# Scattering normalised rows into expert order, in a fused attention and mixture-of-experts kernel

### What is the reference?

```python
h = einsum('bhid,oi,od->bho', x, weighted_sum, weight)      # 4 x 512 x 256
h = concatenate([h, txt], axis=1)                           # 4 x 1024 x 256
h = h + attn(layernorm(h))       # 16 heads of 16, 4 key/value heads, causal, ternary weights
xf = layernorm(h)                # 4096 rows
shared = gelu(xf @ Wfc_s + bfc_s) @ Wproj_s + bproj_s       # 256 -> 1024 -> 256
p, i = top_k(softmax(xf @ Wr), 2); p = p / sum(p)
routed = sum over the two chosen e: p_e * (gelu(xf @ Wfc[e] + bfc[e]) @ Wproj[e] + bproj[e])
out = h + shared + routed
```

### What does the change do?

The 1 KB normalised row itself is scattered from SBUF, twice, to its places in xs_d, which holds for each expert N + 256 rows. Routed tiles are then plain loads of 256 rows in sequence. Tiles are laid over an expert's rows in another way at its end (x_start), and the positions of the outputs follow. The slot table, its token loads, the index copies (in the output gathers too) and the 78 row gathers are gone. The tile of rows after the first norm of the projection (hl_r) and after the second (hl_n) have buffers of their own, and the second waits for the scatters of the half before. The 32 late pieces are loaded in groups of 2 to 4 in place of 6 or 7, with row loads between them. The first 256 rows of each expert's place are cleared at the start. PLAN is arranged anew, about 230 of its lines, with the same kinds of items but for r_tokens, which is gone; c_scatter.0 stands some 30 lines earlier.

```diff
-    slot_d = nc.dram_tensor("slot_d", (NE * N, 1), I32).ap()
+    xs_d = nc.dram_tensor("xs_d", (NE * ROWS, 2 * D), F16).ap()
...
+        for e in range(NE):
+            sp.dma_start(xs_d[e * ROWS:e * ROWS + TS, :].rearrange("(p h) c -> p (h c)", h=2), no_rows
+                         ).then_inc(cleared, 16)
...
-        chunks_at = {-1: (0, 6), 0: (6, 13), 1: (13, 20), SPARE_BUFFERS: (20, 26), SPARE_BUFFERS + 1: (26, 32)}
+        chunks_at = {(-1, 0): (0, 4), (0, 0): (4, 7), (0, 1): (7, 10), (1, 0): (10, 13), (1, 1): (13, 16), (2, 0): (16, 18),
+                     (2, 1): (18, 20), (4, 0): (20, 23), (4, 1): (23, 26), (5, 0): (26, 29), (5, 1): (29, 32)}
...
+                if q == 1 and 0 <= t < FRONT - 4:
+                    load_x(t + 4)
+                elif q == 1 and t >= FRONT - 2:
+                    load_routed(*half_index(t + 4))
+                for n in range(*chunks_at.get((t, q), (0, 0))):
+                    if n == 28:
                         sp.wait_ge(slots_known, NHALF)
                         sp.wait_ge(stored, 32 * NHALF)
-                    for n in range(*chunks_at[t]):
-                        load_late(n)
-                if q == 1 and 0 <= t < FRONT - 4:
-                    load_x(t + 4)
+                        sp.wait_ge(scat, 16 * 2 * TT)
+                    load_late(n)
...
+                if q == 3 and FRONT - 4 <= t < FRONT - 2:
+                    if t == FRONT - 4:
+                        sp.wait_ge(texp_rdy, 2)
+                        sp.wait_ge(scat, 16 * 2 * TT)
+                    load_routed(*half_index(t + 4))
...
+        def load_routed(i, s):
+            r = 2 * i + s - FRONT
+            sp.wait_ge(fT_ps, 2 * i + s - 1)
+            first = sp.value_load(x_start[0:1, bass.ds(r, 1)], min_val=0, max_val=NE * ROWS - TS)
+            sp.dma_start(X[:, s], xs_d[bass.ds(first, TS), :].rearrange("(p h) c -> p h c", h=2)
+                         ).then_inc(X_in[s], 16)
...
                             pool.indirect_dma_start(
-                                out=slot_d,
-                                out_offset=bass.IndirectOffsetOnAxis(ap=scat_idx[:, k % 2, o:o + 1], axis=0),
-                                in_=tok_id[:, HT * k + u:HT * k + u + 1], in_offset=None).then_inc(scat[k % 2], 16)
+                                out=xs_d,
+                                out_offset=bass.IndirectOffsetOnAxis(ap=posi[:, HT * k + u, c:c + 1], axis=0),
+                                in_=hl_n[:, u, :], in_offset=None).then_inc(scat, 16)
...
-        def gather(ri, s):
-            r = 2 * ri + s
-            pool.wait_ge(fT_ps, r + FRONT - 1)
-            pool.wait_ge(slot_in[s], 16 * ri + 16)
-            pool.sem_inc(passed, 1)
-            pool.tensor_copy(idxc[:, s, 0:2], slot[:, bass.ds(2 * r, 2)]).then_inc(ic, 1)
-            pool.wait_ge(ic, r + 1)
-            pool.sem_inc(passed, 1)
-            for h in range(2):
-                pool.indirect_dma_start(
-                    out=X[:, s, h, :], out_offset=None, in_=fs_d,
-                    in_offset=bass.IndirectOffsetOnAxis(ap=idxc[:, s, h:h + 1], axis=0)).then_inc(X_in[s], 16)
...
         def gather_rows(m, n):
 
             u = m % 4
-            pool.tensor_copy(idxc[:, u, :], row[:, 2 * n:2 * n + 2, :].rearrange("p h k -> p (h k)")).then_inc(ic, 1)
-            pool.wait_ge(ic, RT + m + 1)
             for h in range(2):
                 for k in range(2):
                     pool.indirect_dma_start(
                         out=yg[:, u, h, k, :], out_offset=None, in_=ys_d,
-                        in_offset=bass.IndirectOffsetOnAxis(ap=idxc[:, u, 2 * h + k:2 * h + k + 1], axis=0)
+                        in_offset=bass.IndirectOffsetOnAxis(ap=row[:, 2 * n + h, k:k + 1], axis=0)
                     ).then_inc(yg_in[u], 16)
...
                 elif name == "c_norm_apply":
                     dve.wait_ge(c_pow, 2 * k + 2)
-                    apply_norm(L_STEPS * k + 2 * HT, c_norm, yk, mv_c, rstd_c, hl_c)
+                    if k >= 1:
+                        dve.wait_ge(filled[6], AFTER["c_turn2", k - 1, 1])
+                        dve.wait_ge(stored, 32 * k)
+                        dve.wait_ge(scat, 16 * 2 * HT * k)
+                    apply_norm(L_STEPS * k + 2 * HT, c_norm, yk, mv_c, rstd_c, hl_n)
```

More of the change, by code:

```diff
@@ L48 @@
 FT = N // TS
+ROWS = N + TS
 UJ = FJ // 2
@@ L86 @@
 a_norm.0 a_norm_apply.0 a_turn.0.0 a_qkv.0.0 a_qkv.0.1 a_turn.0.1 a_qkv.0.2 a_qkv.0.3 a_squares.0 a_v.0 a_rotary.0 a_scale.0 a_pack_q.0 a_pack_k.0 a_q.0.0 a_q.0.1 a_q.0.2 a_q.0.3 a_k.0.0 a_k.0.1
-m_mix.2.0
-a_norm.1 a_norm_apply.1 a_turn.1.0
+a_norm.1 a_norm_apply.1 m_mix.2.0
+a_turn.1.0
 a_qkv.1.0 a_qkv.1.1 a_turn.1.1
 a_qkv.1.2 a_qkv.1.3 a_squares.1
-a_v.1 w_load.0 a_rotary.1 m_mix.2.1
+w_load.0 a_v.1 m_mix.2.1
 -
+a_rotary.1
 -
--
-a_scale.1 a_pack_q.1 m_mix.2.2
+a_scale.1 w_load.1 m_mix.2.2 a_pack_q.1
 -
@@ L98 @@
 -
-a_q.1.0 a_q.1.1
+a_q.1.0 a_q.1.1 w_split.0
 a_q.1.2 a_q.1.3
 a_k.1.0 a_k.1.1
-w_load.1
+w_load.2
 -
 c_rms.0
-w_split.0 m_mix.2.3
-c_rms_apply.0 a_norm.2
--
--
-a_norm_apply.2 c_turn.0.0 w_split.1 w_load.2
--
[L111 to L171, removed]
@@ L261 @@
[L261 to L275, removed]
--
--
-w_store.35
+m_mix.2.3 c_rms_apply.0 a_norm.2
+-
+c_turn.0.0 a_norm_apply.2 a_norm.3
+-
+w_split.1
+a_turn.2.0
+a_qkv.2.0 c_project.0.0
+c_turn.0.1 w_split.2
+a_qkv.2.1 c_project.0.1
+a_turn.2.1 c_norm.0
+a_qkv.2.2
+a_norm_apply.3 a_qkv.2.3
@@ new lines @@
+c_norm_apply.0 a_squares.2 a_turn.3.0
+c_turn2.0.0 a_v.2 w_load.3
+a_rotary.2 m_mix.4.0
+-
+a_scale.2
+w_split.3 a_pack_q.2 a_qkv.3.0
+w_load.4 a_qkv.3.1 c_logits.0.0
+a_turn.3.1
+a_qkv.3.2 a_pack_k.2 w_load.5
+a_qkv.3.3 c_turn2.0.1 w_split.4
+m_mix.4.1 a_squares.3 a_v.3 c_logits.0.1
+-
+a_q.2.0 c_top2.0
+a_q.2.1 a_q.2.2 w_store.4
+w_load.6 a_q.2.3 a_k.2.0
+a_rotary.3 a_k.2.1 a_scale.3
+-
+-
+c_slots.0 w_split.5 a_pack_q.3
+c_rms.1
+-
+w_split.6 m_mix.4.2 a_pack_k.3
+a_q.3.0 w_store.5 a_q.3.1 c_rms_apply.1
@@ new lines @@
+-
+-
+c_scatter.0 c_turn.1.0 w_load.7
+c_project.1.0 w_split.7
+w_load.8 c_turn.1.1
+c_project.1.1 c_norm.1
+w_load.9
+a_q.3.2 c_norm_apply.1 a_q.3.3
+-
+a_k.3.0 a_k.3.1
+c_turn2.1.0
+c_logits.1.0
+w_store.6 w_store.7
+c_rms.2 c_rms_apply.2 m_mix.4.3
+a_norm.4 c_turn2.1.1 a_norm_apply.4
+w_split.8
+c_logits.1.1 w_split.9 w_load.10
+c_turn.2.0 a_turn.4.0
+a_qkv.4.0 w_store.8
+a_norm.5 c_project.2.0 a_qkv.4.1
+a_turn.4.1 c_turn.2.1
+a_norm_apply.5 a_qkv.4.2
+a_qkv.4.3 c_top2.1 a_squares.4
+c_project.2.1 w_store.9 w_split.10
@@ new lines @@
+a_turn.5.0 a_v.4 w_load.11
+c_norm.2 w_store.10 m_mix.6.0 c_slots.1
+-
+m_mix.6.1 c_scatter.1 w_load.12 a_rotary.4
+a_scale.4
+a_qkv.5.0
+a_qkv.5.1 a_pack_q.4 a_pack_k.4 c_norm_apply.2
+a_turn.5.1 a_q.4.0
+a_qkv.5.2
+a_qkv.5.3
+a_squares.5 a_q.4.1
+w_split.11 w_split.12 a_v.5 c_turn2.2.0 m_mix.6.2
+w_load.13
+a_q.4.2
+a_q.4.3 a_k.4.0 w_store.11 a_rotary.5
+c_logits.2.0 a_scale.5
+-
+a_pack_q.5 a_k.4.1
+c_turn2.2.1 w_split.13
+m_mix.6.3 w_load.14 w_store.12 a_pack_k.5 a_q.5.0
+c_rms.3 w_store.13 w_split.14
@@ new lines @@
+w_load.15
+a_q.5.1 a_q.5.2
+c_logits.2.1 c_rms_apply.3 w_store.14
+w_split.15
+c_turn.3.0
+c_top2.2 c_project.3.0 w_load.16
+a_q.5.3 c_slots.2 w_split.16 w_store.15
+a_k.5.0
+w_load.17
+c_turn.3.1 w_split.17
+c_project.3.1 a_k.5.1 c_scatter.2 c_norm.3 w_store.16
+w_load.18
+w_store.17
+c_norm_apply.3
+-
+c_rms.4
+c_turn2.3.0
+c_logits.3.0 c_rms_apply.4 a_norm.6
+w_split.18
+c_turn2.3.1
+a_norm_apply.6 w_load.19
+w_store.18
+a_norm.7 c_logits.3.1 w_split.19 a_turn.6.0
+a_qkv.6.0 c_top2.3 a_qkv.6.1 a_turn.6.1 a_norm_apply.7
@@ new lines @@
+w_load.20 c_turn.4.0 a_qkv.6.2 a_qkv.6.3
+w_load.21 w_store.19 a_squares.6 w_split.20
+w_load.22 c_project.4.0
+w_store.20
+c_turn.4.1 w_split.21
+-
+c_slots.3 a_turn.7.0 a_v.6
+w_load.23 a_rotary.6 c_scatter.3 w_store.21 w_split.22 c_project.4.1
+a_scale.6 a_pack_q.6
+w_split.23 a_qkv.7.0
+a_qkv.7.1 c_norm.4
+a_pack_k.6 a_turn.7.1 w_store.22
+w_store.23 a_q.6.0 a_qkv.7.2
+w_load.24
+c_norm_apply.4 a_qkv.7.3 a_q.6.1 a_squares.7 a_q.6.2
+w_load.25
+a_v.7 a_q.6.3 a_k.6.0 w_split.24
+c_turn2.4.0 w_store.24 a_rotary.7
@@ new lines @@
+c_logits.4.0
+w_split.25
+a_k.6.1
+-
+c_turn2.4.1 a_scale.7
+w_load.26 a_pack_q.7 w_split.26 a_pack_k.7 c_logits.4.1
+w_load.27
+w_store.25
+a_q.7.0 w_split.27
+-
+w_load.28 w_store.26
+c_top2.4 c_rms.5 w_store.27
+c_slots.4 w_split.28 a_q.7.1 w_load.29 c_scatter.4
+a_q.7.2 c_rms_apply.5
+a_q.7.3
+a_k.7.0
+a_k.7.1 c_turn.5.0 w_load.30 w_split.29
+c_project.5.0 w_store.28
+c_turn.5.1 w_store.29
+-
+c_project.5.1 c_norm.5 w_load.31 w_split.30 w_load.32
+-
+c_norm_apply.5
+c_rms.6
+-
+c_turn2.5.0 w_split.31
@@ L279 @@
+c_logits.5.0
+-
+c_turn2.5.1 c_rms_apply.6
+w_store.30
+c_logits.5.1
+c_top2.5 c_turn.6.0 w_split.32
+c_slots.5
+c_project.6.0 w_load.33
+w_store.31 c_turn.6.1
+-
+c_project.6.1 w_split.33
+c_scatter.5 w_load.34
+c_norm.6
+w_store.32
+-
+w_store.33 w_load.35
+c_norm_apply.6 w_split.34 w_split.35
+c_turn2.6.0
+c_logits.6.0
+-
```

(141 more changed lines are left out.)

149 lines of the change are left out of this document (24 added, 125 removed).

### What does the profiler show before the change?

One profiled execution on the slowest core, in us unless ns is written; L12 is line 12 of the kernel. 1 busy time (PEld: TensorE's weight loads), 2 busy tenths in 40 slices (PEclk: granted clock), 3 DMA queues, 4 the chain that ended last, 5 costly groups with the idle time before them and its releaser, 6 DMA issues.

```text
span 1264.5 us, 29240 instructions
## 1 busy us (share of the span) xinstructions
PE 1102.5 (87%) x10194; PEld 779.4 (62%) x10195; DVE 728.8 (58%) x1502; ACT 605.5 (48%) x1034; POOL 329.0 (26%) x423
## 2 busy tenths in 40 slices
PE   5279999999965999849978399999999999999993
PEld 4144445544531344213867289999899999999893
DVE  5446687787834878535646064444555554444674
ACT  0146886788735987728535033333222233334441
POOL 1202131021330323503302222222222222210775
PEclk9589999999977999879989699999999999999997
DMA  7011123432195336975988411111111111112664
GB/s 217 10 34 51 51 68 115 137 118 84 41 80 98 111 124 140 97 98 127 233 279 131 153 39 47 49 50 50 50 49 42 50 47 48 46 52 78 180 207 152
DMA packets 79425, 121.21 MB, mean 96 GB/s; under 512 B 15760, under 2 KB 52880, under 8 KB 79216
## 3 DMA queue, kind: packets, MB, share of 16 engines
q1 hardware_dynamic: 70432, 101.32, 33.2%
q0 software_dynamic: 8912, 18.79, 5.7%
HBM read 78.23 MB, written 41.84 MB: 95 GB/s over the span
## 4 chain that ended last, share of the span: by engine, by line
PE 67%; DMA 12%; POOL 7%; ACT 5%; issue 5%; DVE 3%; SPq 1%; another core or an unknown queue 0%; POOLq 0%; DVEq 0%; ACTq 0%
PE ps L1632 18%; PE ps L1651 17%; PE ps L1581 9%; PE ps L1567 6%; POOL wts L906 5%; PE ps L1486 5%; ACT wts L976 3%; PE ps L1563 3%; DMA wl_d<-split 3%; DMA stage<-L_ffn_Wfc 3%; PE ps L1503 2%; DMA work<-fs_d 2%; DMA slot_d<-tok_id,scat_idx 2%; PE ps L1610 2%; PE ps L1498 2%
## 5 line engine op out<-in xcount | busy, mean ns | idle before, releaser
L995 ACT ACTIVATE work<-ps,bfc_t 128x256 f32<-128x256 f32 x408 | 171.0, 470 | 378.1 <-PE ps L1632 362.5
L976 ACT ACTIVATE wts<-ps 128x1024 f32<-128x1024 f32 (+3 forms) x384 | 293.2, 816 | 83.9 <-PE ps L1567 66.7
L1632 PE MATMUL ps<-work,wts 128*128 128x256 f16 x2640 | 300.6, 274 | 6.8 <-issue 6.8
L1632 PEld LDWEIGHTS ps<-work,wts 128*128 (+1 forms) x2640 | 259.2, 98 | 38.5 <-issue 7.3
L1651 PE MATMUL ps<-wts,work 128*128 (+1 forms) x2448 | 276.6, 273 | 1.1 <-DVE work L1357 1.1
L1651 PEld LDWEIGHTS ps<-wts,work 128*128 128x128 f16 x2448 | 237.9, 98 | 28.5 <-issue 1.4
L1581 PE MATMUL ps<-wts 128*32 128x512 f32 (+3 forms) x1536 | 167.4, 509 | 0.0
L1357 DVE TENSOR_TENSOR work<-work 128x512 f16<-128x512 f32 x204 | 139.3, 692 | 19.4 <-ACT work L1006 13.8
L1567 PE MATMUL ps<-wts 64*128 64x512 f16 (+3 forms) x768 | 124.1, 338 | 24.6 <-ACT wts L976 24.0
L1339 DVE COPY work<-ps 128x1024 f16<-128x1024 f16 x55 | 38.0, 691 | 184.8 <-PE ps L1610 184.6
L883 POOL DMA_INDIRECT work<-fs_d,idxc x78 | 94.7, 1214 | 43.9 <-POOL idxc L879 31.6
(11 more groups left out here) (160 smaller groups left out, 1096.5 us busy)
## 6 DMA issues: line engine op xcount, KB each, us to landing
wl_d<-split SPq DMA_DIRECT2D x32, 512.0 KB
wts<-wl_d SPq DMA_DIRECT2D x32, 512.0 KB, 10.2
ys_d<-stage SPq DMA_DIRECT2D x39, 256.0 KB, 2.0
wts<-x SPq DMA_DIRECT2D x16, 512.0 KB, 3.7
stage<-L_ffn_Wfc SPq DMA_DIRECT2D x16, 512.0 KB
stage<-L_ffn_Wproj SPq DMA_DIRECT2D x16, 512.0 KB
fs_d<-wts SPq DMA_DIRECT2D x8, 512.0 KB
h_d<-work SPq DMA_DIRECT2D x8, 512.0 KB
```

What stands on the lines that cost most here:

```text
L976: act.activation(pbuf[:, u % 4, :, 0:w], ps[:, 2 * (u % 2):2 * (u % 2) + 2, 0:w], ACT.Exp, scale=HD ** -0.5).then_inc(e_done, 1)
L995: ins = act.activation(G[:, j, :], ps[:, v, a * TS:(a + 1) * TS], ACT.Gelu_apprx_tanh, bias=bfc_t[:, bass.ds(e * FJ + j, 1)], scale=1.0 / WS)
L1632: ins = pe.matmul(ps[:, v, a * TS:(a + 1) * TS], wts[:, bass.ds(w0 + (wpart * PART + o), P)], XT[:, s, 2 * xpart + c, :], start=n == 0, st ...
```

### What were the times without the change?

| what | value |
|---|---|
| median of three runs | 1261.95 us (1259.42 to 1272.14) |
| profiled execution, its own time | 1266.28 us |
| span of the profile | 1264.5 us |
| mean granted TensorE clock | 0.942 |
| busy share: PE, DVE, ACT, POOL | 87%, 58%, 48%, 26% |
| chain that ended last, by engine | PE 67%, DMA 12%, POOL 7%, ACT 5%, issue 5%, DVE 3% |
| software queue q0 | 8912 packets, 18.79 MB, 5.7% of the engines' time |
| gathers for routed tiles (L883) | 78, mean 1214 ns on GpSimd |
| slot scatters (L861) | 64, mean 1085 ns |
| output gathers (L906) | 64, mean 1019 ns |

### Faster or slower?

Run time went down by 7.0%.

The changed kernel takes 1173.47 us (median of 4, 1172.62 to 1175.63) against 1262.38 us for the kernel before on the same chip: a ratio of 0.930, 95% interval 0.927 to 0.933.

A forecast was written before the change was run, and what follows sets the result against it. The prediction held TensorE full mid-routed-stage, with gains only where it starves: 10 + 12 + 10 + 4 = 36 us, less about 4 us for clearing and scattering traffic, gives 32 us, or 1230 us, range 1200 to 1260 us.

The forecast's parts named there:

- the end of attention: End of attention, 34.24 us wait on one weight load: new plan and earlier scatters may thin the jam, 10 us saved.
- the first shared tiles: First shared tiles, waits for rows and a store: small weight bursts with row loads between return about 12 of 32.6 us.
- the entry to the routed tiles: Entry to routed tiles: a plain load replaces the table's round trip, index copy and gather; 10 us saved.
- the tail: 64 output gathers at the end: without 16 index copies and their waits the chain is perhaps 4 us shorter.
- The 4 us for traffic: Clearing and scattering traffic: a cost of about 4 us, taken off the 36 us of gains.
- the way to the other side: Attention: 8.4 MB scatters jam weight queues, VectorE waits 35 us over seven halves; near 1272 us; slower by over 1%: 0.12.

### Why was the prediction wrong?

The forecast was 1230 us, in a range of 1200 to 1260; measured was 1173. The direction was right, and so were the places that it named: the end of attention, the first shared tiles, the entry to the routed tiles and the tail. A stall of the same kind earlier in attention was missed. The cause was not seen, and so the terms for attention, the shared tiles and the entry were far too small.

**The main cause.** The kernel before scattered 4-byte row numbers into a table in which the parts of the eight experts lay 16,384 bytes apart. While such scatters were under way, other transfers on the DMA engines slowed: in one stretch of 47 us the engines had a busy share of 0.95 and moved 92 GB/s, TensorE was busy 24.34 us and its granted clock fell to 0.75. The change does away with these writes. Moving the parts to 17,408 bytes apart, and nothing else, brought the kernel before to a ratio of 0.942 (0.938 to 0.946), against 0.930 (0.927 to 0.933) for the whole change. Enlarging the table at the old distance left it at 0.998. Putting 4-byte scatters at the old distance into the changed kernel brought that back to 1.002, and at the new distance to 0.944. So with 4-byte writes the loss hangs on the distance. Size by itself is worth less: 1 KB writes in the kernel before, whose experts' parts then lay 4,194,304 bytes apart, gave 0.938 (0.934 to 0.941), hardly apart from the 0.942 of 4-byte writes at 17,408 bytes; in the changed kernel the step from 4 bytes to 1 KB gave 0.944 to 0.930. No run wrote larger pieces at 16,384 bytes, or tried a third distance for the tiny ones, so whether that distance needs tiny writes to do harm stays open.

What happens at that distance inside the memory no run here shows. In the Trainium skill, "DMA: Bandwidth & Descriptors", section "Latency and other measured facts", copies between tensors with a row pitch of 2 MiB or 4 MiB run at 164 and 103 GB/s, and 4 KiB of padding on the 4 MiB pitch brings back 214; it offers colliding memory channels as an inference. The trace agrees in kind, at a distance 128 times smaller than 2 MiB: 1 KiB of padding brought 226 GB/s in the stretch where there had been 92. For scattered 1 KB rows no such slowness was seen here: they gave 0.938 with the experts' parts 4 MiB apart. In the Trainium skill, "DMA: Bandwidth & Descriptors", section "Specifications", a transfer under 512 B becomes a read-modify-write. That fits the smaller loss that tiny size brings, but no trace of these shows such a step.

**The jam in attention: 10 us counted, 47.2 measured.** This is the step that failed. The prediction took the wait of 34.24 us on a weight load for a queue that a new order of the work might thin, and said that 8.4 MB of scattered rows might make it worse. The wait was the scatters' own doing. A second piece of the same kind, 40.46 us on a weight store from 350.46 us on, lay outside the part of the chain that was read. It held about half of the loss: with the distance alone changed, TensorE was busy 45.79 us in place of 25.56 in the 50 us around it, and 44.68 in place of 24.34 in the 47 us around the piece of 34.24. With the distance alone changed, attention ended near 546 us in place of 600, and with 1 KB scatters alone, the old order kept, at 540.86. The new order of the work alone, with the 4-byte scatters kept, gave 12 us of the whole time (ratio 0.991).

**Shared tiles and entry to the routed tiles: 12 and 10 us counted, 40.2 measured together.** This step failed too. The prediction gave the 12 to small bursts of weight loads, between which rows and stores need not queue. Large bursts put back into the changed kernel took 1174.03 us against 1173.47, so the small ones are worth nothing measurable there. The wait of 21.01 us for rows stayed (23.12 us) with the distance alone changed, and was gone with 1 KB scatters in the old order with its large bursts, so the bursts alone do not make it; it went with the 4-byte writes. The entry was slow because the last 4-byte scatter took 20.72 us until its landing released the token loads, and SyncE, which waited there, issued the last weight loads only after it. With 1 KB scatters in the kernel before that landing took 5.91 us. From the first shared tile to the last routed one the kernel before takes 563.9 us, with the distance alone changed about 550, with 1 KB scatters 541.6 (540.86 to 1082.44), and the changed kernel 523.7. So about 14 of the 40.2 us came with the distance and 9 more with large writes. Dropping the token loads, index copies and gathers is part of the last 17.9 us, which are an upper bound for it, since the order of the work differs too. About 8 us of them can be read off: with 1 KB scatters in the kernel before, SyncE spent 616.41 to 624.56 us of the chain on six token loads before it issued the last weight loads.

**The tail: 4 us counted, 5.1 measured.** The 16 index copies are gone, and the first four gathers take 5.06 us in place of 5.51. With 1 KB scatters in the kernel before, index copies kept, the tail stayed at 101.1 us. This term held.

**The 4 us for traffic, and the way to the other side.** The prediction feared that VectorE would wait for scatters to land before each second norm, at 5 us for each of seven halves. It waits three times, 12.5 us in all and 6.5 at most, and one such landing of 7.72 us is on the chain. Attention ends 11.6 us later than with 1 KB scatters in the old order (552.45 against 540.86), so this order of work with its new waits does cost something in attention; how the 11.6 us divide between order and waits was not tried. With 4-byte scatters at the old distance in the changed kernel that same wait came to 62.9 us in six times: the mechanism that the prediction feared is there, and is small where the rows land fast.

The spans add up. The kernel before with 1 KB scatters has a span of 1183.5 us; the changed one loses 11.6 us in attention against it and gains 17.9 up to the last routed tile and 5.2 in the tail (101.1 against 95.9), which gives 1172.0.

### What carries over to other kernels?

When the DMA engines are nearly full and move little, ask what small transfers run at that time and to which addresses, before asking how the queue is ordered: here a distance of 16,384 bytes between the eight parts that 4-byte writes went to cost 5.8% of the time, and 1,024 bytes more between them removed that. A change that gains by leaving such writes out should be tried against the kernel with only the distance changed, or the gain is credited to the wrong part. And read the chain over the whole span: two stalls of the same kind beside the same scatters, one on a store and one on a load, point away from one crowded burst.

### What did the runs show of the hardware?

- Tiny scattered writes slowed transfers of another queue. The median 512 KB load of weights takes 4.5 us from issue to landing in the changed kernel; one was waited for 34.24 us beside 4-byte scatters at 16,384 bytes, whose own queue carried 0.02 MB from 500 to 660 us.
- The distance mattered more than the number of bytes (two distances were tried with 4-byte writes): 64 scatters of 1 KB rows (8.4 MB) in the kernel before gave a ratio of 0.938, 64 scatters of 4 bytes at 17,408 bytes 0.942, and the same at 16,384 bytes is the kernel before itself, ratio 1.
- Such writes land late even alone: with the DMA engines at a busy share of 0.01, the last 4-byte scatter of a group at 16,384 bytes landed 19.52 us after it began.
- The time of GpSimd for a scatter tells nothing of this: its median is 958 ns for 4 bytes in the kernel before and 962 ns for 1 KB there. Only the landings differ, 20.72 against 5.91 us behind the last one.
- TensorE's clock was lower where it stood idle: its granted clock was 0.72 and 0.75 in the two stalled stretches, where it was busy half of the time, and 1.00 (2.4 GHz) in the same stretches with the larger distance, where it was busy over 90%.
